# Two warm-up products on TensorE ahead of a mixture of dense blocks, instead of one

**Profile.** One profiled execution on the slowest core, in us unless ns is written; L12 is line 12 of the kernel. 1 busy time (PEld: TensorE's weight loads), 2 busy tenths in 40 slices (PEclk: granted clock), 3 DMA queues, 4 the chain that ended last, 5 costly groups with the idle time before them and its releaser, 6 DMA issues.

```text
span 89.5 us, 1290 instructions; the slowest of 8 cores (87.6 to 89.5 us)
## 1 busy us (share of the span) xinstructions
PE 83.2 (93%) x488; PEld 62.4 (70%) x488; DVE 42.4 (47%) x83; ACT 35.0 (39%) x59; POOL 20.7 (23%) x27
## 2 busy tenths in 40 slices
PE   5349999999999999999999999999999999999980
PEld 2024468888852798967989538876688889779970
DVE  0058983889900000667238703476635334015970
ACT  4224656673202240592275236769143240111000
POOL 1000878722874400003720700220120000000000
PEclk9999999999999999999999999999999999999999
DMA  0999999999999999999999988998313300000033
GB/s 13 188 236 320 309 304 319 330 311 330 351 289 362 351 344 333 341 355 337 341 351 304 370 319 187 267 299 288 136 59 114 120 0 0 0 0 7 0 117 117
DMA packets 5462, 20.40 MB, mean 228 GB/s; under 512 B 976, under 2 KB 2384, under 8 KB 3664
## 3 DMA queue, kind: packets, MB, share of 16 engines
q0 software_dynamic: 1920, 13.11, 43.4%
q1 hardware_dynamic: 3120, 6.89, 25.8%
q10 hardware_dynamic: 416, 0.32, 1.6%
HBM read 19.27 MB, written 1.05 MB: 227 GB/s over the span
## 4 chain that ended last, share of the span: by engine, by line
PE 91%; DMA 5%; DVE 1%; issue 0%; SPq 0%
PE hid L314 22%; PE hid L370 8%; PE job_bank L435 8%; PE hid L408 8%; PE hid L449 7%; PE out_bank L354 7%; PE job_bank L354 7%; DMA raw<-swi_in 5%; PE job_bank L386 4%; PE out_bank L333 4%; PE job_bank L333 4%; PE job_bank L388 2%; PE job_bank L335 2%; PE out_bank L335 2%; PE hid L420 2%; PE job_bank L500 1%
## 5 line engine op out<-in xcount | busy, mean ns | idle before, releaser
L314 PE MATMUL hid<-x_hi,home 128*128 128x512 f32 x56 | 19.2, 404 | 0.0
L666 DVE SCALAR_TENSOR_TENSOR h_lo<-hid,h_hi 128x512 fp32r<-128x512 f32 x18 | 12.3, 689 | 10.8 <-ACT h_hi L544 10.8
L683 DVE TENSOR_TENSOR home<-raw,home 128x1024 fp32r<-128x1024 f32 (+1 forms) x13 | 14.0, 1099 | 5.5 <-ACT home L574 5.4
L544 ACT ACTIVATE h_hi<-hid 128x512 fp32r<-128x512 f32 x18 | 10.8, 598 | 13.0 <-PE hid L314 9.8
L574 ACT ACTIVATE home<-raw 128x1024 fp32r<-128x1024 f32 (+1 forms) x13 | 12.1, 954 | 1.8 <-DMA raw<-swi_in 1.8
L314 PEld LDWEIGHTS hid<-x_hi,home 128*128 128x128 f32 x56 | 10.5, 188 | 2.7 <-issue 0.7
L314 PE MATMUL hid<-x_lo,home 128*128 128x512 f32 x28 | 11.0, 392 | 0.0
L261 POOL DMA_INDIRECT raw<-wi_in,row_of x6 | 6.9, 1144 | 10.9 <-DVE row_of L734 7.9
L449 PE MATMUL hid<-x_raw,raw 128*128 128x512 f32 x8 | 6.4, 982 | 2.6 <-DMA raw<-swi_in 2.6
L261 POOL DMA_INDIRECT raw<-wo_in,row_of x6 | 5.7, 944 | 12.6 <-PE job_bank L435 11.1
L299 POOL DMA_INDIRECT e_rows<-unit_out,row_to x4 | 4.7, 1168 | 16.8 <-DVE unit_out L767 10.6
(11 more groups left out here) (100 smaller groups left out, 116.4 us busy)
## 6 DMA issues: line engine op xcount, KB each, us to landing
raw<-swo_in SPq DMA_DIRECT2D x2, 512.0 KB, 8.7
raw<-swi_in SPq DMA_DIRECT2D x1, 1024.0 KB, 11.0
raw<-swo_in SPq DMA_DIRECT2D x1, 1024.0 KB, 7.0
raw<-swi_in SPq DMA_DIRECT2D x3, 256.0 KB, 6.1
g_sb<-g_in SPq DMA_DIRECT2D x1, 768.0 KB, 8.9
x_raw<-x_in SPq DMA_DIRECT2D x2, 256.0 KB, 4.7
xs_raw<-xt_in SPq DMA_DIRECT2D x1, 512.0 KB, 10.5
e_out<-e_rows SPq DMA_DIRECT2D x1, 512.0 KB, 3.7
```

The source lines that it names most:

```text
L314: mm = pe.matmul(hid[q % HIDS][:, 0:n], w[:, o:o + P], x[:, c, x0:x0 + n], start=(c == 0 and i == 0), stop=(c == DC - 1 and i == 2))
L544: act.activation(to, frm, how).then_inc(hid_taken, 1)
L666: dve.scalar_tensor_tensor(out=to, in0=frm, scalar=0.0, in1=upper_part.bitcast(F32), op0=ALU.max, op1=ALU.subtract).then_inc(h_lo_done, 1)
L683: dve.tensor_tensor(lo[:, a:b], src[:, a:b], hi[:, a:b].bitcast(F32), ALU.subtract).then_inc(w_lo_done, 1)
```

**Timings so far.**

- median of 3 runs: 90.62 us (90.59 to 90.84)
- the profiled execution's own time: 91.64 us
- its span, slowest core (core 2): 89.5 us
- spans of the 8 cores: 87.6 to 89.5 us
- TensorE matmul busy: 83.2 us, 93%
- VectorE / ScalarE / GpSimd busy: 47% / 39% / 23%
- TensorE's share of the chain that ended last: 91%
- granted TensorE clock, all 40 slices: full

**Computes.**

```python
def _dense(x, wi_, wo_):
    return jax.nn.relu(x @ wi_) @ wo_
# x: (64, 64, 256), hidden size F = 1024, 5 experts, 2 shared blocks, float32
s0 = _dense(x, swi[0], swo[0])
s1 = _dense(x, swi[1], swo[1])
h = jax.nn.relu(jnp.einsum('bsd,bdf->bsf', x, wi[type_label]))
eo = jnp.einsum('bsf,bfd->bsd', h, wo[type_label])
gate_in = jnp.concatenate([eo[:, 0], s0[:, 0], s1[:, 0]], axis=-1)
w = jax.nn.softmax(jax.nn.relu(gate_in @ g1) @ g2, axis=-1)[:, :, None, None]
return x + eo * w[:, 0] + s0 * w[:, 1] + s1 * w[:, 2]
```

**Patch.** The number of warm-up products goes from one to two. The loop, the tile and the bank they write stay the same.

```diff
@@ -40,7 +40,7 @@
 GROUP = 32
 GROUPS = P // GROUP
 HIDS = 4
-WARMUP = 1
+WARMUP = 2
 FOUR = FC // 2
```

**Outcome.** Run time went down by 0.52%.

The changed kernel takes 90.37 us (median of 12 runs) against 90.73 us for the kernel before (median of 12); the ratio is 0.9948, with a 95% interval of 0.9924 to 0.9973. Two of these twelve runs (with those of the experiments, 3 of 25 with two warm-up products, 7 of 12 with three, 1 of 14 with none, none of 64 of the kernel before) took 101 to 102 us with a granted clock near 0.83 on some cores, and the ratios leave out such runs and every run more than 1.5% above the fastest of its kernel (here one of 91.57 us). The forecast of 90.2 us (89.6 to 90.8) holds the measured time.

What follows compares the result with a forecast made beforehand. TensorE was taken to bound the kernel (91% of the chain). Of a possible 1.5 us (1.1 of start plus 0.4 of slow pass) it took 0.4: 90.62 - 0.4 = 90.2 us, range 89.6 to 90.8.

Steps and rivals of the forecast that it cites:

- TensorE bounds the kernel, and its start is passed on whole: Whole kernel: 91% of the chain is TensorE's; cores 2 and 4 start the next group 1.21 us apart, end 1.5 apart.
- The second product fits into idle time: Before the first real products: adds about 1.7 us, ends near 4.8, before data at 5.65 (core 2) and 5.41 (core 4).
- the forecast's strongest way to a slower kernel: Start of the last-ending core: pace rises no earlier, the second product delays early data by 0.2 us, giving 90.8 us.
- It brings full pace earlier on some cores, not on all: First real products: longer warm-up brings full pace earlier on some cores; up to 0.9 us of idle time remains before data.
- The gain is capped by the split weights: Start of the next group: it needs split weights, first VectorE step ending near 10.4 us on core 2; core 4 gains nothing.
- the prediction's sum: Core 2's possible gain at the next group: 1.1 us of earlier start plus 0.4 of slow first pass.
- 0.4 of a possible 1.5 us: Whole kernel: the unprofiled slowest core often lies between cores 2 and 4 or is held by weights, so 0.4 us gained.
- A rival in which every warm-up product counts by its amount: Warm-up, from the experiments: each product helps alike wherever it stands, about 0.4 to 0.5 us; no chance was given.

**Why the prediction was right.**

The main cause: with two warm-up products TensorE comes to full pace about 3 us earlier (mean over the cores 6.6 us instead of 9.6 in the profiled executions), so fewer cores are still working through their first products when the split weights are ready: one of eight instead of five. The whole kernel is timed by its slowest core, and in the one profiled execution of the kernel before that was a core of this kind. Compared again on a chip where the kernel before took 91.45 us, the added product gave a ratio of 0.9944 [0.9921, 0.9968], the same as at first (0.9948). That the gain is real is shown by these two comparisons; that it comes through the earlier pace is read from one profiled execution of each kernel on each side, as the runs that moved the pace or the work by other means were too noisy to decide it by time.

Point by point:

- TensorE bounds the kernel, and its start is passed on whole: right. From the end of the first split pass to the end of the span all 16 profiled cores, before and after, took 77.1 to 77.4 us. The two cores compared in the prediction differed by 1.21 us in the start of that pass and by 1.5 in their ends; the missing 0.33 is the longer pass itself (0.80 against 0.47). It is not without limit: in the second comparison's profile of the changed kernel the same stretch took 77.2 to 78.1 us, and two cores waited another 0.3 and 0.5 us in it for later VectorE splits.
- The second product fits into idle time: right. It took 1.70 us and ended at 4.78 us at the latest. On two cores with data at 4.40 us the real products began at 4.57, and both cores later waited 0.8 and 1.1 us for weights. On a third the first weights were loaded at 4.13 us and the product began at 4.58, and that core then waited 1.50 us for its second half of the data. So delays of 0.2 and of at most 0.45 us cost nothing. This was the forecast's strongest way to a slower kernel.
- It brings full pace earlier on some cores, not on all: right. One core kept half pace until 9.58 us, and it became the slowest at 88.5 us. The granted-clock row reads full speed in that stretch (1.00 from 5.5 to 9.0 us), and so does every slice of the page but the last; the pace has to be read from the passes, 0.85 us apart and then 0.43, a factor of two as between the lower level (1.2 GHz) and the upper (2.4 GHz). That it is the clock which changes is thus inferred from the pace. The Trainium skill, in "TensorE: Matmul & The Clock Gate", Part 1, says that the array's clock is halved by default and that activity releases it. The traces agree: every profiled core begins at the lower pace and reaches the upper one while its products run. It also says that the moment depends on where the first matmul falls in a watch that does not start with the kernel, and varies by 500 ns either way. The traces agree that it varies where the work is the same, but by more: with three warm-up products, which on all eight cores kept TensorE busy without a gap from 1.00 us until the upper pace was reached, that pace came at 4.28 to 4.43 us on five cores and at 6.09 to 7.08 on three.
- The gain is capped by the split weights: right. Seven of eight cores start the split chunks within 0.15 us of the end of the first weight split, and six of those show TensorE idle for 0.7 to 1.2 us just before. That 0.15 us is missing from the prediction's sum: the latest core could win 1.0 us of start and not 1.1, and 0.33 of slow pass and not 0.4. A third product brought full pace at 5.2 us on average, and six of eight cores still waited for their weights, 0.2 to 0.5 us (ratio 0.9978 [0.9924, 1.0033]). Leaving out one of the first four real products gave 0.9971 [0.9929, 1.0012], so two passes less work, 0.9 to 1.7 us on a core at its own pace, are worth at most 0.7%.
- The size, 0.4 of a possible 1.5 us: close, with some luck. The ratio means 0.47 us (0.0052 times 90.7), the medians differ by 0.36. The possible gain was smaller than stated even in the profiled execution: without any backlog the slowest core would have begun its split products at 10.54 us and ended at 88.2 (an estimate: 10.54, a pass of 0.47 and the 77.2 us behind it), and a core whose weights were split only at 10.76 would have been the slowest, at 88.5 us instead of 89.5. The share of 0.4 was a guess at how often a late core would set the end, and the spans of many runs give what it stood for: on one chip the slowest core gained 0.55 us on average and the mean core 0.29.

A rival in which every warm-up product counts by its amount has fallen: with none at all the kernel took as long as with one (1.0001 [0.9965, 1.0038]). That one product ended at 3.08 us, 1.2 to 2.6 us ahead of the data. What the position of a product is worth is open: one product held back to 2.75 us brought the mean time of full pace to 8.6 us, in one profiled execution, but its ratio, 0.9975 [0.9927, 1.0024], leaves out neither no gain nor the whole gain.

**What to carry to other kernels.**

When the slowest of several cores is the metric, look at the first microseconds on every core: a start-up cost that varies from core to core is paid at its worst value, so removing it from the tail gives more than the mean core shows (0.55 against 0.29 us here). When sizing a TensorE warm-up, compare its end with the landing of the data: here one product that stopped 1.2 to 2.6 us short brought nothing measurable, and two that stopped at 4.78 us brought 0.5%. These two differ in amount as well as in position, and no run here separates the two. Then look for what binds next, here VectorE's weight split, before adding more.

**What the runs showed of the hardware beyond that.**

- Full pace came anywhere between 4.53 and 9.58 us on the eight cores of one execution, though all began their warm-up at 1.00 us; with one product between 8.17 and 11.51 us. On one core it came inside the warm-up itself, whose four passes took 3.51 us there and 3.78 on the other seven.
- Less work on TensorE is not surely faster, and more is not surely slower: two of eight passes left out gave 0.9971 [0.9929, 1.0012], two warm-up passes added gave 0.9944 [0.9921, 0.9968], on the same chip. The intervals overlap, so which of the two is faster is not shown.
- The next weight load can tell the pace too late. With two passes left out, seven of eight cores show their first load at full pace only among the split products, at 10.2 us or later. Yet on one of them the six passes took 4.30 us, against 5.46 where all ran at half pace, so the pace had risen within them.
- A late second half of the data costs more at the lower pace. Without any warm-up product, two cores of one execution had it at 9.76 and 10.22 us. The first then took 3.75 us for four passes and its span was 91.0 us, the second 1.96 us and 89.9. That execution took 93.12 us. Of the kernel before, 12 of 64 executions took 92.0 to 93.6 us at full granted clock, against none of 22 with two products (at most 91.57). No trace of the kernel before shows such an execution, so its cause there, and whether the second product prevents it, is open.
